# The Gram matrices of a batch are copied out of PSUM by ScalarE at the head of the next batch, the biases once

## The edit

The four copies of `ps_gram` into `gb` leave VectorE's `gram_moments` and are made by ScalarE in `copy_gram`, before its first round of the next batch (for the last batch, before the rounds that end the stage). ScalarE waits for the Gram matrices and for the last read of `gb`; VectorE's moments and TensorE's `quadratic` wait for the copies. The copy of three bias columns into `bt` is made once, ahead of the loop.

```diff
             def gram_moments(b):
                 g = ps_gram[b % 2][:, 0:2 * (C + 1)].rearrange("p (s c) -> p s c", c=C + 1)
-                dve.wait_ge(gram_done, b + 1)
-                for i in range(2):
-                    part = slice(C * i, C * i + C)
-                    dve.tensor_copy(gb[part, :, C * i:C * i + C], g[part, :, 0:C])
-                    dve.tensor_copy(gb[part, :, P + i:P + i + 1], g[part, :, C:C + 1])
+                dve.wait_ge(gram_copied, b + 1)
...
                 step(dve.tensor_copy(mus[0:C, 5:6], ps_tiny[0:C, mu_cols + 5:mu_cols + 6]))
-                dve.tensor_copy(bt[0:C, 1:4], braw[0:C, 1:4])
...
-            step(dve.memset(gb[:, :, :], 0.0))
-            dve.sem_inc(mats_ready, 1)
+            dve.tensor_copy(bt[0:C, 1:4], braw[0:C, 1:4])
+            dve.memset(gb[:, :, :], 0.0).then_inc(mats_ready, 1)
...
             def quadratic(b):
                 pe.wait_ge(vt_ready, b + 1)
+                pe.wait_ge(gram_copied, b + 1)
...
+            def copy_gram(b):
+                g = ps_gram[b % 2][:, 0:2 * (C + 1)].rearrange("p (s c) -> p s c", c=C + 1)
+                act.wait_ge(gram_done, b + 1)
+                if b == 0:
+                    act.wait_ge(mats_ready, 1)
+                else:
+                    act.wait_ge(u_done, b)
+                for i in range(2):
+                    part = slice(C * i, C * i + C)
+                    act.activation(gb[part, :, C * i:C * i + C], g[part, :, 0:C], ACT.Copy)
+                    ins = act.activation(gb[part, :, P + i:P + i + 1], g[part, :, C:C + 1], ACT.Copy)
+                ins.then_inc(gram_copied, 1)
+
             for n in range(STEPS):
                 b, k = divmod(n, CHUNKS)
+                if b > 0 and k == 0:
+                    copy_gram(b - 1)
                 if b > 0 and k < 12:
                     take_round(b - 1, 2 * k)
...
+            copy_gram(B - 1)
             for q in range(0, ROUNDS, 2):
                 take_round(B - 1, q)
```

More of the change, by code:

```diff
@@ L186, in build @@
         gram_read = sem("gram_read")
+        gram_copied = sem("gram_copied")
         aw_done = sem("aw_done")
```

## The program it belongs to

```python
x = x + haar_mix(_gn(x), w_LL, b_LL, w_LH, b_LH, w_HL, b_HL, w_HH, b_HH)
        # Haar transform of both axes, a 64x64 matrix and a bias for each band, inverse transform
x = x + dct_conv(_gn(x), weights1, weights2)
        # DCT of both axes, 2 x 32 x 32 modes mixed over the channels, DCT back

def _gn(v, G=32, eps=1e-5):       # pairs of channels share a mean and a variance
    g = v.reshape(B_, G, C_ // G, H_, W_)
    m = jnp.mean(g, axis=(2, 3, 4), keepdims=True)
    s = jnp.var(g, axis=(2, 3, 4), keepdims=True)
    return ((g - m) / jnp.sqrt(s + eps)).reshape(v.shape)
```

## Where the time went without the edit

| | before |
|---|---|
| median of three runs | 1512.49 us |
| profiled execution, its own time | 1515.48 us |
| its span | 1513.7 us |
| TensorE busy | 1390.2 us (92%) |
| VectorE busy | 1184.3 us (78%) |
| ScalarE busy | 561.6 us (37%) |
| GpSimd busy | 428.3 us (28%) |
| granted TensorE clock, mean | 0.97 |
| a butterfly's two halves on VectorE (L481, L488), two operations each, mean of one | 2285 and 2291 ns |
| 173 to 250 us (77 us, one batch), busy: TensorE, VectorE, ScalarE | 73.13, 75.26, 32.91 us |
| chain that ended last | PE 54%, DVE 37%, DMA 4% |

### Profiler output for the unedited kernel

How to read it: one execution, slowest core, us unless ns; L and a number is a source line. 1 busy time by engine, 2 the same in 40 slices (tenths; PEclk the granted TensorE clock), 3 DMA queues, 4 the chain that set the end, 5 groups by cost and what they waited for, 6 DMA issues and landing times.

```text
span 1513.7 us, 46639 instructions
## 1 busy us (share of the span) xinstructions
PE 1390.2 (92%) x21266; PEld 1085.3 (72%) x21266; DVE 1184.3 (78%) x1484; ACT 561.6 (37%) x784; POOL 428.3 (28%) x158
## 2 busy tenths in 40 slices
PE   3789999999999999986489999999999999999997
PEld 2567676767676767665478888888888887878875
DVE  7999999999999999762137777767777777677787
ACT  0125343534353535331014443444434343434322
POOL 0000000000000000110115555455555554545543
PEclk9899999999999999998769999999999999999999
DMA  6665656655656665689939999999999999999998
GB/s 251 233 223 215 236 224 238 224 218 213 225 217 235 224 236 225 249 301 359 402 96 359 369 380 360 364 379 361 380 362 369 370 363 378 363 366 367 363 414 337
DMA packets 76085, 455.87 MB, mean 301 GB/s; under 512 B 8432, under 2 KB 22896, under 8 KB 24176
## 3 DMA queue, kind: packets, MB, share of 16 engines
q1 hardware_dynamic: 72432, 443.84, 77.2%
q10 hardware_dynamic: 3456, 9.05, 2.1%
HBM read 310.78 MB, written 142.08 MB: 299 GB/s over the span
## 4 chain that ended last, share of the span: by engine, by line
PE 54%; DVE 37%; DMA 4%; SPq 2%; issue 1%; ACT 1%; POOL 0%; DVEq 0%; ACTq 0%; POOLq 0%
PE ps_o L784 30%; DVE lh L488 17%; DVE t L481 17%; PE ps_o L800 9%; PE ps_h L771 9%; PE ps_gram L613 2%; PE ps_x L665 2%; DMA lh<-weights 2%; PE ps_f L756 1%; SPq L306 1%; DMA f<-f_scr 1%; DMA xr<-x 1%; DMA lh<-xt 1%; PE ps_x L654 1%; PE ps_aw L627 1%
## 5 line engine op out<-in xcount | busy, mean ns | idle before, releaser
L576 DVE SCALAR_TENSOR_TENSOR ot<-ps_o,bias,hi 128x256 f32<-128x256 f32 (+1 forms) x768 | 384.2, 591 | 182.8 <-ACT hi L888 182.7
L377 POOL TENSOR_TENSOR lohi<-xr 128x1024 f32<-128x1024 f32 x128 | 383.1, 2993 | 439.2 <-DVE lohi L566 439.2
L784 PE MATMUL ps_o<-lohi,wlh 128*128 128x256 f32 x2048 | 479.9, 387 | 1.7 <-POOL lohi L377 1.7
L784 PEld LDWEIGHTS ps_o<-lohi,wlh 128*128 128x128 f32 x2048 | 378.7, 190 | 79.4 <-issue 24.8
L888 ACT ACTIVATE hi<-ps_o,bias 128x256 f32<-128x256 f32 (+1 forms) x384 | 264.7, 1013 | 437.9 <-PE ps_o L800 437.9
L613 PEld LDWEIGHTS ps_gram<-lh 128*64 128x64 f32 x8192 | 260.1, 141 | 108.6 <-DVE lh L488 61.1
L613 PE MATMUL ps_gram<-lh 128*64 128x65 f32 x8192 | 277.9, 227 | 61.7 <-DVE lh L488 58.6
L481 DVE TENSOR_TENSOR t<-lh 128x2048 f32<-128x2048 f32 x128 | 287.2, 2285 | 12.1 <-DMA lh<-xt 10.4
L488 DVE TENSOR_TENSOR lh<-t 128x2048 f32<-128x2048 f32 x128 | 287.9, 2291 | 6.5
L346 POOL TENSOR_TENSOR rstd<-var,table 128x1 f32<-128x1 f32 x16 | 37.1, 2316 | 616.4 <-DVE var L406 616.4
L566 DVE TENSOR_TENSOR lohi<-xr 128x1024 f32<-128x1024 f32 x128 | 169.8, 1326 | 23.7 <-DMA xr<-x 23.6
(11 more groups left out here) (70 smaller groups left out, 385.5 us busy)
## 6 DMA issues: line engine op xcount, KB each, us to landing
lh<-xt SPq DMA_DIRECT2D x128, 1024.0 KB, 6.8
xr<-x SPq DMA_DIRECT2D x128, 1024.0 KB, 9.1
out<-ot SPq DMA_DIRECT2D x128, 1024.0 KB, 6.2
lh<-weights SPq DMA_DIRECT2D x16, 2048.0 KB, 17.5
f<-f_scr ACTq DMA_DIRECT2D x8, 512.0 KB, 8.1
f_scr<-fo ACTq DMA_DIRECT2D x60, 64.0 KB, 7.2
spec_scr<-spec SPq DMA_DIRECT2D x7, 512.0 KB, 4.7
sq<-spec_scr SPq DMA_DIRECT2D x16, 224.0 KB, 12.2
```

The costliest lines, as they stand in the source:

```text
L377: pool.tensor_tensor(lohi[n % LOHI][:, 1, :, :], v[:, :, 0, :], v[:, :, 1, :], ALU.subtract).then_inc(hi_ready, 1)
L576: ins = dve.scalar_tensor_tensor(ot[n % OUT][:, r, j, :], ps_o[p % PAIRS][:, at, 0, :], bias3[:, 0, b:b + 1], hi[p % 2][:, at, :], ALU.add ...
L784: ins = pe.matmul(ps_o[p % PAIRS][:, 2 * bank:2 * bank + 2, s, :], wlh3[:, b, s, :], lohi[n % LOHI][:, s, 4 * h + 2 * bank:4 * h + 2 * ban ...
```

## Measured

Run time stayed within half a per cent, down by 0.4%.

The changed kernel takes 1508.09 us (median of 7 runs, 1507.61 to 1511.98), the kernel before 1513.41 us over its 7 runs. The ratio is 0.996, with a 95% interval of 0.9942 to 0.9979: 5.3 us by the medians, 3 to 9 us by the interval. The profiled execution after is the slowest of its seven.

What follows compares the result with a forecast made beforehand. VectorE was taken to bound the first stage, up to about 642 us. From 1512.5 us, 5.7 us came off for seven batches and 0.3 us was added for the last, giving 1507.1 us, range 1504.5 to 1511.

Steps and rivals of the forecast that it cites:

- VectorE is the bound of the stage: First stage, up to about 642 us: VectorE sets the pace, busy for 75.3 of a batch's 77 us.
- 0.82 us a batch, 5.7 us in seven batches: Between VectorE's butterflies: 0.74 us for Gram copies and 0.08 for the bias copy leave each of seven batches.
- The copies are hidden on ScalarE: Head of a batch: ScalarE's four reads fit into the 2.23 us it idles before the first turn.
- ScalarE's copies take 1.0 to 1.3 us: Head of a batch: estimated time of four short reads on ScalarE, which takes 0.60 us for 128x512.
- 0.3 us charged in the last batch: Last batch, no butterflies to hide behind: moments and first turn wait for ScalarE's copies, adding 0.3 us.
- the tail term: The 0.3 us added for the last batch, where moments and first turn wait for ScalarE's copies.
- the case on the other side: First stage: TensorE's first turn is evicted later, VectorE waits, 5.7 us are lost, 1514 us; no separate chance given.

## Review

### Why the prediction was right

It forecast 1507.1 us, with a range of 1504.5 to 1511, as a saving of 5.4 us; the kernel takes 1508.09 us, 5.3 us less by the medians. That the two savings lie 0.1 us apart is partly luck: the interval runs from 3 to 9 us, the forecast set out from 1512.49 us where seven runs gave 1513.41, and the measured price of the removed work, with the two small misses below put right, adds up to 6.1 us. The main cause is that VectorE sets the pace of the first stage, and in seven of eight batches the Gram copies stood in series between its butterflies: 0.74 us a batch. With these copies alone put back on VectorE the kernel took 1513.8 us, 0.9988 of the kernel before in the same job (1515.25 us), where the change gives 0.996, and a batch grew from 77.07 to 77.81 us. A batch is measured here between two landmarks, the starts of the constant terms (`spec<-spec,dcv`), at which VectorE meets ScalarE once a batch. It is undisturbed when VectorE's wait at the landmark that ends it is 0.37 or 0.38 us (9.46 or 9.47 at the seventh).

**VectorE is the bound of the stage: right.** The whole page has TensorE busy for 92% and VectorE for 78%, and a batch of 77 us has TensorE at 73.1 us; yet VectorE paces it. With the copies four times over on VectorE, an undisturbed batch grew from 77.81 to 80.08 us, by 2.27 us for three sets of 0.74 to 0.75 us, and the seven batches together by 15.6 us. What VectorE spends there between butterflies, the kernel spends. The Trainium skill, "Perfetto Trace Analysis", section "Identifying the Most-Contended Engine", judges TensorE's headroom not by the busy share of its matmuls but, besides the FLOP rate, by that of its weight loads, and takes the engine with the highest share. By the weight loads the trace agrees: in the batch from 173 to 250 us before the change they fill 54.2 of 77 us, and VectorE is busy for 75.3.

**0.82 us a batch, 5.7 us in seven batches: right to 0.02 us in an undisturbed batch, not shown for all seven.** Undisturbed batches went from 77.87 to 77.91 us down to 77.07 to 77.08 us, 0.74 for the Gram copies and 0.08 for the bias copy. The sum has to be taken from start to start. The four copies' durations add up to 0.87 us (0.28, 0.14, 0.29 and 0.16), but each starts before the one ahead of it has ended, and the group moves the next operation by 0.74 us. The bias copy shows it more: a duration of 0.16 us, a price of 0.08.

**The copies are hidden on ScalarE: right.** It had waited 2.23 us for the first turn at the head of a batch and now waits 1.68 us. With its copies left out after the first batch, an undisturbed batch took 77.06 to 77.09 us, no less, and the kernel 0.9961 of the time before. With three times the copies such a batch still took 77.06 to 77.10 us.

**ScalarE's copies take 1.0 to 1.3 us: too much.** They take 0.67 us, from 405.46 to 406.13. I had scaled from a read of 128x512 in 0.60 us and left the overlap out. The Trainium skill, "Perfetto Trace Analysis", section "Optimizing Scalar/DVE Operations", puts the access overhead of an operation on PSUM at about 51 ns for ScalarE and 125 ns for VectorE. By these figures ScalarE would save 0.3 us in four reads, as an estimate. The trace agrees in direction only: from the first start to the last end ScalarE needs 0.67 us where VectorE needs 0.73 for the same four reads.

**0.3 us charged in the last batch: mis-sized, it is nothing.** From the last batch's first constant terms to the end of its rounds are 31.90 us before (642.49 to 674.39), 31.89 us after (638.25 to 670.14) and 31.89 us with no copy there at all. TensorE's first turn takes about a microsecond in any case, and the copies are done before it ends: ScalarE still waited 0.44 us for that turn. VectorE waits 0.64 us for the copies, but with its own copies it had started the diagonal product 1.10 us after the constant terms (642.49 to 643.59), and now it does so 0.96 us after them (638.25 to 639.21).

```profile
639.21 0.29 DVE L393 TENSOR_TENSOR diag<-ps_gram,table 128x128 f32<-128x128 f32 x1 [0.64 <-ACT gb L861]
...
639.62 1.03 ACT L848 ACTIVATE lh<-ps_x 128x512 f32<-128x512 f32 x1 [0.44 <-PE ps_x L640]
```

Only three times the copies came through: they lengthened the last batch by 1.53 us.

**A term that the sum lacked: 0.34 us at the start.** The clear of `gb` had been followed by a wait for its own completion before VectorE went on, and the change takes that wait away. The second butterfly starts at 21.82 us in place of 22.25, and the third at 30.90 in place of 31.41; of these 0.51 us, 0.17 lie ahead of the first butterfly, in the load. It is small beside the spread of the runs, but it has the size of the tail term that I had thought of.

**TensorE falls behind because ScalarE evicts its first turn later, and VectorE waits for it, the case on the other side: it did not come from the copies.** VectorE does meet TensorE's work once a batch, and two batches gained 0.57 and 0.64 us in place of 0.82 because that wait was 0.65 and 0.56 us long, not 0.38. But the kernel that leaves out ScalarE's copies after the first batch has such a batch too, with a wait of 1.22 us. In the batch whose wait grew to 0.65 us a set of Gram matmuls took 2.37 us in place of 2.09, at a granted clock of 1.00.

Whether the shorter batches themselves bring such waits stays open. Over the six batches from the first landmark to the seventh, the kernel after, the one without ScalarE's later copies and the one with three times the copies took 3.6, 2.3 and 2.1 us more than six undisturbed batches would; the kernel before took 1.6 us more, and the kernels with one and with four sets of copies on VectorE, the bias copy made once, 0.4 and 0.5. That is one execution of each. If it holds in general, part of the 5.7 us is paid back to TensorE, as the case on the other side had it for another reason.

Open, too, is the stretch behind the first stage: it took 839.3 us before, 840.1 after, 838.6 without the later copies and 841.9 with four sets, one execution of each. That scatter is as large as the terms argued about here, so single spans could not have settled them; the landmarks inside the first stage did, for the undisturbed batches.

### What to carry to other kernels

Find the engine that paces the stage by who waits for whom, not by the busy share of the whole page, and count the small operations between its large ones by the time from start to start. Moving such an operation pays that in each period in which no other engine then holds up the one that sets the pace, as long as the engine that takes it has idle time at that very place and not only on average. Read the gain between equal landmarks in each period, where it shows to a few hundredths of a microsecond in periods with equal waits, while whole spans scatter by microseconds.

### What the runs showed of the hardware that was not expected

TensorE's granted clock falls to half for a short time after some of its short waits, but not after all. In the kernel after, it waited for VectorE until 626.77 us:

```profile
626.77 2.76 PE L609 MATMUL ps_gram<-lh 128*64 128x65 f32 x64 [1.95 <-DVE lh L484]
629.30 2.91 PE L661 MATMUL ps_x<-hs,vt 128*64 128x512 f32 x8
632.14 1.08 PE L623 MATMUL ps_aw<-lh,table 128*32 128x512 f32 x8
633.15 2.09 PE L609 MATMUL ps_gram<-lh 128*64 128x65 f32 x64
635.07 1.89 PE L661 MATMUL ps_x<-hs,vt 128*64 128x512 f32 x8
```

The same 64 matmuls take 2.76 and then 2.09 us, the same eight 2.91 and then 1.89; the granted clock is 0.76 from 626 to 633 us. In the kernel before the same place, at 632.66 us and after a wait of 1.75 us, shows no fall. The cost of that fall passes to VectorE, whose wait in the last batch is 11.12 us in place of 9.46. Both kernels have another such fall near 320 us (0.73 from 318 to 324 before, 0.66 from 316 to 321 after), and VectorE's wait is 2.01 and 1.97 us there in place of 0.38. One fall at that place, shortly before VectorE meets TensorE, thus costs about 1.6 us, two batches' worth of the change. Elsewhere a fall can be free: with four sets of copies on VectorE, TensorE waits 3.2 us for VectorE once a batch, from 117 us on, and the 64 matmuls behind that wait take in turn 3.60, 2.09, 3.57, 2.09, 3.64, 2.09 and 3.54 us. The granted clock around the slow ones is 0.89 to 0.91 over 15 to 20 us (from 113, 270 and 430 us), and 1.00 around the fast ones (190 to 202, 350 to 365 us). Yet VectorE's wait at the landmarks that follow stays between 0.37 and 0.52 us (9.47 at the last, as with one set).

With four sets of copies on VectorE, a wait of 2.16 us in the last batch was followed by a granted clock of 0.50, which is 1.2 GHz in place of 2.4 GHz, over 6 us. The Trainium skill, "TensorE: Matmul & The Clock Gate", section "What's actually happening", names two states, 1.2 GHz and 2.4 GHz. The trace agrees: in slices of 1 us from 660 to 666 us each shows 0.50, and near 630 us in the kernel after they go from 1.00 through 0.97 to 0.50 at 628 to 631 us and through 0.82 back to 1.00, so that 0.76 is a mean over both levels.
